# One six-layer kernel: norms in two parts, attention's products in another order, a shorter rank product, and products with the identity in TensorE's waits

### What is the reference?

```python
x = x + cross_attention_0(layernorm(x), ctx_1024, ...)   # 16 heads, each over 2048 context rows
x = x + ssd_scan(layernorm(x), ...)                      # projection, conv, chunked scan, gate, projection
x = x + top1_experts_relu(layernorm(x), ...)             # 8 experts, 512 -> 2048 -> 512
x = x + cross_attention_1(layernorm(x), ctx_1024, ...)   # causal mask, 16 heads
x = x + self_attention(layernorm(x), ...)                # 16 heads, column 0 of the probabilities handled apart
x = x + top1_experts_silu(layernorm(x), ...)             # 8 experts, 512 -> 256 -> 512

# the routing of an expert layer
gate_logits = jnp.einsum('bsd,ed->bse', x, gate_w) + gate_b + expert_bias
top_idx = jnp.argmax(gate_logits, axis=-1)
```

### What does the change do?

Four things.

1. A norm is done in parts: n0 and n1 in blocks (0, 1) and (2, 3), n2, n4 and n5 in blocks (0, 1, 2) and (3), n3 in one part as before. The first part is normalized, and its blocks transposed and copied, before the later blocks' outputs are added.
2. In a head of the first attention, the transposes of the third and fourth quarter of the probabilities come right after the projection of K, and the four products with V come together after the first projection of V (one of them ahead of it at the first head of a batch), where they were interleaved with the transposes and projections.
3. `rank_products` makes the same five prefix sums from 6 wider products, where there were 14 small ones.
4. `keep_clock` puts products of the identity with the constant table `rows` (128 x 512, float32) into the bank that is written next, in these waits, with their number: norm n1 ahead of block 2 (4), the first scan output of block 0 (2), the first gated transpose (8), n2, n4 and n5 ahead of block 3 (2 each), each rank product (2 each), after the first experts' loop (1), ahead of n3 (7), and the first transposes of the self attention's probabilities (5). Their results are overwritten.

```diff
+        def norm_parts(n):
+            if n == 3:
+                return (range(0, B),)
+            return (range(0, 2), range(2, B)) if n < 2 else (range(0, B - 1), range(B - 1, B))
...
-            def std(n):
-                act.wait_ge(var_ready[n], 1)
-                act.activation(small[:, 1], small[:, 0], ACT.Sqrt).then_inc(std_ready[n], 1)
+            def std(n, part):
+                own = slice(norm_parts(n)[part].start, norm_parts(n)[part].stop)
+                act.wait_ge(var_ready[n], part + 1)
+                act.activation(small[:, 1, own], small[:, 0, own], ACT.Sqrt).then_inc(std_ready[n], 1)
+
+            def norm_turned(tiles, n, dst):
+                for part, own in enumerate(norm_parts(n)):
+                    std(n, part)
+                    for b in own:
+                        turn_read_one(tiles, NORMS[n], dst, b)
...
-            def layernorm(n, with_stats=True):
...
+            def normalize(n, part):
+                own = norm_parts(n)[part]
+                c = slice(own.start, own.stop)
+                for b in own:
+                    ins = dve.bn_aggr(mv[:, b], stats[:, b])
+                step(ins)
+                dve.tensor_scalar(small[:, 0, c], mv[:, c, 1], EPS, None, ALU.add).then_inc(var_ready[n], 1)
+                dve.wait_ge(std_ready[n], part + 1)
+                rsqrt(small[:, 0, c], small[:, 1, c], small[:, 2, c])
+                for b in own:
+                    dve.tensor_scalar(xn[:, b], X[:, b], mv[:, b, 0:1], small[:, 1, b:b + 1],
+                                      ALU.subtract, ALU.mult).then_inc(xn_ready[n], 1)
...
-            def add_output(tiles, st, bias=None):
+            def add_output(tiles, st, n, bias=None):
...
+                for part, own in enumerate(norm_parts(n)):
+                    for b in own:
+                        tiles.wait_ready(dve, (st, b))
+                        ins = dve.tensor_tensor(X[:, b], ps[:, tiles.bank((st, b))], X[:, b], ALU.add)
+                        ins.then_inc(tiles.read["dve"], 1)
+                        if b > own.start:
+                            tiles.wait_read(dve, (st, b - 1))
+                            dve.bn_stats(stats[:, b - 1], X[:, b - 1])
+                    tiles.wait_read(dve, (st, own.stop - 1))
+                    step(dve.bn_stats(stats[:, own.stop - 1], X[:, own.stop - 1]))
+                    normalize(n, part)
...
         def _(pe):
-            def turn(tiles, st, src, wait):
+            def keep_clock(bank, products):
+
+                for _ in range(products):
+                    pe.matmul(ps[:, bank], ident[:], rows[:, 0:512], start=True, stop=True, skip_group_check=True)
+
+            def turn(tiles, st, src, wait, idle=()):
 
                 for b in range(B):
+                    tiles.wait_free(pe, (st, "turn", b))
+                    if b in idle:
+                        keep_clock(tiles.bank((st, "turn", b)), idle[b])
                     wait(b)
-                    tiles.wait_free(pe, (st, "turn", b))
...
                 if before:
-                    values(s - 1, i - 1, n + (i - 1) // 4, 0)
                     turn_probs(s - 1, 2)
-                    values(s - 1, i - 1, n + (i - 1) // 4, 1)
                     turn_probs(s - 1, 3)
+                ahead = 1 if before and i % H == 0 else 0
+                for q in range(ahead):
+                    values(s - 1, i - 1, n + (i - 1) // 4, q)
                 if vt:
                     pe.wait_ge(k_read, s + (NZB + 1))
                     project_v(tile + 1, vt[0], pair)
                 if before:
-                    values(s - 1, i - 1, n + (i - 1) // 4, 2)
+                    for q in range(ahead, 4):
+                        values(s - 1, i - 1, n + (i - 1) // 4, q)
                 if len(vt) > 1:
                     wait_v(v0 + 1)
                     project_v(tile + 2, vt[1], pair)
-                if before:
-                    values(s - 1, i - 1, n + (i - 1) // 4, 3)
...
-            turn(tiles2, "n1", xn, lambda b: pe.wait_ge(xn_ready[1], b + 1))
+            pe.wait_ge(rows_loaded, 16)
+            turn(tiles2, "n1", xn, lambda b: pe.wait_ge(xn_ready[1], b + 1), {2: 4})
...
                 if n % 4 == 3:
+                    if b == 0:
+                        tiles2.wait_free(pe, ("y", 0, 0))
+                        keep_clock(tiles2.bank(("y", 0, 0)), 2)
...
+            tiles2.wait_free(pe, ("gturn", 0, 0))
+            keep_clock(tiles2.bank(("gturn", 0, 0)), 8)
...
-            turn(tiles2, "n2", xn, lambda b: pe.wait_ge(xn_ready[2], b + 1))
+            turn(tiles2, "n2", xn, lambda b: pe.wait_ge(xn_ready[2], b + 1), {3: 2})
...
             def rank_products(tiles, l):
 
+                tiles.wait_free(pe, "rank")
+                keep_clock(tiles.bank("rank"), 2)
                 pe.wait_ge(onehot_ready[l], 1)
-                tiles.wait_free(pe, "rank")
-                for b in range(B + 1):
-                    out_b = ps[:, tiles.bank("rank"), b * E:(b + 1) * E]
-                    for n in range(min(b, B - 1) + 1):
-                        ins = pe.matmul(out_b, upper[:] if n == b else ones[:], onehot[:, n],
-                                        start=(n == 0), stop=(n == min(b, B - 1)))
+                R = ps[:, tiles.bank("rank"), 0:(B + 1) * E].rearrange("p (b e) -> p b e", b=B + 1)
+                pe.matmul(R[:, 0], upper[:], onehot[:, 0], start=True, stop=True, skip_group_check=True)
+                for n in range(B):
+                    ins = pe.matmul(R[:, n + 1:], ones[:], onehot[:, n:n + 1].to_broadcast([P, B - n, E]),
+                                    start=(n == 0), stop=(n == B - 1), skip_group_check=True)
+                    if n == 0:
+                        pe.matmul(R[:, 1:B], upper[:], onehot[:, 1:], start=False, stop=False, skip_group_check=True)
...
+            keep_clock(0, 1)
             combine(0, 0)
             pe.wait_ge(xg_ready[0], TILES + 1)
+            keep_clock(0, 7)
...
-                turn(tiles3, "n" + st, xn, lambda b: pe.wait_ge(xn_ready[norm], b + 1))
+                turn(tiles3, "n" + st, xn, lambda b: pe.wait_ge(xn_ready[norm], b + 1), {3: 2} if st == "4" else ())
...
                 def turns(b):
+                    if st == "4" and b == 0:
+                        tiles3.wait_free(pe, ("t" + st, b, 0))
+                        keep_clock(tiles3.bank(("t" + st, b, 0)), 5)
...
-            turn(tiles3, "n5", xn, lambda b: pe.wait_ge(xn_ready[5], b + 1))
+            turn(tiles3, "n5", xn, lambda b: pe.wait_ge(xn_ready[5], b + 1), {3: 2})
```

More of the change, by code:

```diff
@@ L745, in turn_read_one @@
                                ACT.Copy).then_inc(tiles.read["act"], 1)
-            std(0)
-            turn_read(tiles1, "n0", xnT0)
+            norm_turned(tiles1, 0, xnT0)
             act.wait_ge(w_loaded, 16)
@@ L822, in _ @@
             turn_read(tiles2, "a0", xnT)
-            std(1)
-            turn_read(tiles2, "n1", xnT)
+            norm_turned(tiles2, 1, xnT)
             act.wait_ge(pad_zero, 1)
@@ L877, in _ @@
                                    ACT.Copy).then_inc(tiles2.read["act"], 1)
-            std(2)
-            turn_read(tiles2, "n2", xnT)
+            norm_turned(tiles2, 2, xnT)
             tiles2.wait_ready(act, "oneT")
@@ L915, in small_attention @@
             def small_attention(st, norm, kbias, wait_w):
-                std(norm)
-                turn_read(tiles3, "n" + st, xnT)
+                norm_turned(tiles3, norm, xnT)
                 for m in range(G):
@@ L979, in _ @@
             small_attention("4", 4, "bk2", 9)
-            std(5)
-            turn_read(tiles3, "n5", xnT)
+            norm_turned(tiles3, 5, xnT)
             act.wait_ge(choice_ready, 1)
@@ L1029, in add_expert_output, with layernorm @@
                     dve.wait_ge(y_added[l], b + 1)
-            def layernorm(n, with_stats=True):
-                if with_stats:
-                    for b in range(B):
+            def normalize(n, part):
[10 more added lines that the diff above has]
+                                      ALU.subtract, ALU.mult).then_inc(xn_ready[n], 1)
+            def layernorm(n):
+                for part, own in enumerate(norm_parts(n)):
+                    for b in own:
                         if n == 0:
@@ L1164, in _ @@
             dve.wait_ge(masks_made, 9)
-            add_output(tiles2, "o0", "bo0")
-            layernorm(1, with_stats=False)
+            add_output(tiles2, "o0", 1, "bo0")
             preb = pre.rearrange("p m (b t) -> p m b t", b=B)
@@ L1276, in _ @@
                                          ALU.mult, ALU.mult).then_inc(gated_ready, 1)
-            add_output(tiles2, "mo")
-            layernorm(2, with_stats=False)
+            add_output(tiles2, "mo", 2)
             def gating(tiles, st, bias):
@@ L1431, in small_attention @@
             def small_attention(st, norm, qbias, vbias, obias):
-                layernorm(norm, with_stats=(st == "3"))
```

(11 more changed lines are left out.)

### What does the profiler show before the change?

One profiled execution on the slowest core, in us unless ns is written; L12 is line 12 of the kernel. 1 busy time (PEld: TensorE's weight loads), 2 busy tenths in 40 slices (PEclk: granted clock), 3 DMA queues, 4 the chain that ended last, 5 costly groups with the idle time before them and its releaser, 6 DMA issues.

```text
span 1588.3 us, 26502 instructions
## 1 busy us (share of the span) xinstructions
PE 1474.8 (93%) x10360; PEld 1089.0 (69%) x10360; DVE 763.8 (48%) x1182; ACT 596.4 (38%) x1091; POOL 216.3 (14%) x368
## 2 busy tenths in 40 slices
PE   7999999999999999999798789999999979797797
PEld 4877577766777577765444747999999935444576
DVE  5234644445344544444475822555555534527422
ACT  4144534445344533444234311544444403424111
POOL 4211420115111321110003001000000102203100
PEclk9999999999999999999899886999999989999799
DMA  5150401022011400115100051799999740210075
GB/s 227 27 206 23 135 18 28 23 80 79 17 25 28 133 21 21 28 27 213 60 1 0 35 210 55 281 350 343 350 340 353 257 185 1 92 68 1 20 285 178
DMA packets 46793, 191.61 MB, mean 121 GB/s; under 512 B 8040, under 2 KB 8168, under 8 KB 31344
## 3 DMA queue, kind: packets, MB, share of 16 engines
q1 hardware_dynamic: 45424, 186.13, 32.6%
q0 software_dynamic: 1280, 4.20, 0.8%
HBM read 158.31 MB, written 15.20 MB: 109 GB/s over the span
## 4 chain that ended last, share of the span: by engine, by line
PE 83%; DVE 7%; ACT 3%; issue 2%; POOL 2%; SPq 2%; DMA 2%; DVEq 0%; ACTq 0%; POOLq 0%
PE ps L1603 10%; PE ps L1867 10%; PE ps L1605 10%; PE ps L1604 10%; PE ps L1575 8%; PE ps L1649 8%; PE ps L1567 7%; PE ps L1640 6%; PE ps L1660 4%; PE ps L2006 2%; POOL arena L715 2%; PE ps L1559 1%; ACT probs L773 1%; PE ps L2016 1%; DMA arena<-tokens_at 1%
## 5 line engine op out<-in xcount | busy, mean ns | idle before, releaser
L1102 DVE TENSOR_REDUCE negmax<-ps 128x1 f32<-128x1024 f32 x128 | 151.4, 1221 | 65.4 <-PE ps L1640 65.3
L1110 DVE COPY probsT<-ps 128x512 f32<-128x512 f32 x128 | 87.9, 687 | 176.2 <-PE ps L1649 175.8
L1867 PEld LDWEIGHTS ps<-arena,w1q 128*128 128x128 f32 x1408 | 163.8, 193 | 3.3 <-issue 0.8
L1867 PE MATMUL ps<-arena,w1q 128*128 128x128 f32 x1408 | 164.2, 277 | 0.0
L1649 PEld LDWEIGHTS ps<-ident,probs 128*128 128x128 f32 x1024 | 111.0, 143 | 74.9 <-issue 74.5
L1649 PE MATMUL ps<-ident,probs 128*128 128x128 f32 x1024 | 157.4, 288 | 0.1
L1603 PE MATMUL ps<-w_hi,ctx_hi 128*128 128x256 f32 x512 | 149.5, 292 | 7.8 <-DVE V L1094 7.0
L773 ACT ACTIVATE probs<-ps,negmax 128x1024 f32<-128x1024 f32 x128 | 141.6, 1113 | 19.2 <-PE ps L1649 19.2
L1605 PE MATMUL ps<-w_hi,ctx_lo 128*128 128x256 f32 x512 | 144.8, 283 | 0.0
L1604 PE MATMUL ps<-w_lo,ctx_hi 128*128 128x256 f32 x512 | 144.8, 283 | 0.0
L1405 DVE TENSOR_TENSOR w_lo<-arena,w_hi 128x2048 fp32r<-128x2048 f32 x44 | 100.9, 2293 | 86.4 <-ACT w_hi L891 86.4
(11 more groups left out here) (248 smaller groups left out, 2388.2 us busy)
## 6 DMA issues: line engine op xcount, KB each, us to landing
w1q<-in_w SPq DMA_DIRECT2D x44, 1026.0 KB, 7.5
arena<-in_w SPq DMA_DIRECT2D x44, 1024.0 KB, 9.5
ctx_raw<-in_ctxT SPq DMA_DIRECT2D x16, 1024.0 KB, 4.8
K_rows<-K_tile SPq DMA_DIRECT2D x256, 64.0 KB, 2.0
tokens_at<-zeros SPq DMA_DIRECT2D x24, 256.0 KB, 3.5
arena<-in_wg SPq DMA_DIRECT2D x11, 512.0 KB, 4.3
arena<-in_wu SPq DMA_DIRECT2D x11, 512.0 KB, 5.3
arena<-in_wd SPq DMA_DIRECT2D x11, 512.0 KB, 6.4
```

Source lines behind the costliest of these rows:

```text
L1102: ins = dve.tensor_reduce(negmax[:, i % 2, 1 + c:2 + c], ps[:, 2 * c:2 * c + 2], AX.XY, ALU.max)
L1867: ins = pe.matmul(ps[:, q % 2, m * P:(m + 1) * P], w1q[q][:, k * FQ + m * P:k * FQ + (m + 1) * P], xg[:, k], start=(k == 0), stop=(k == KD ...
```

### What were the times without the change?

| | |
|---|---|
| time, median of 3 runs | 1587.29 us (1581.87 to 1589.53) |
| the profiled execution's own time, and its span | 1590.19 us, 1588.3 us |
| busy: TensorE, VectorE, ScalarE, GpSimd | 93%, 48%, 38%, 14% |
| mean granted TensorE clock | 0.958 of full speed |
| chain of waits that ended last: TensorE, VectorE, ScalarE | 83%, 7%, 3% of the span |
| TensorE waits for the norm's `xn` (L1559) | 33.5 us, 6 times, longest 10.1 |
| TensorE waits for the gated scan output (L1796) | 7.2 us, once |
| TensorE waits for the scaled probabilities of the small attentions (L1935) | 11.9 us, 17 times, longest 5.5 |
| TensorE waits for the one-hot matrix (L1814) | 3.9 us, twice |

### What was expected?

TensorE, busy 93% of the span, was taken to bound the kernel. Attention 14, norms 12, rank 9 and clock 19 us sum to 54, less 3 for late fillers, giving 1536 us, between 1519 and 1556.

### Did it help?

Faster: a run takes 2.8% less time than it did.

The changed kernel takes 1541.89 us (median of 4 runs, 1535.04 to 1545.08) against 1587.7 us before (1581.87 to 1589.53): a ratio of 0.9716, 95% interval 0.969 to 0.9742, or 45.8 us less. The profiled execution after took 1535.04 us, the fastest of its four, and the one before 1590.19 us, so the two traces differ by 55 us where the medians differ by 46. The remaining three runs after had a mean granted clock of 0.968 to 0.974, the profiled one 0.979.

The account below looks back on a forecast made before the run.

Parts of the forecast that it names:

- The attention: First attention: pooling the V products and the transposes saves about 0.2 us in each of 64 heads, plus some waits: 14 us.
- The norms: At n1, n2, n4 and n5: with only one or two blocks behind the wait, about 3 us go at each: 12 us.
- The rank: In both routings: six products for fourteen take about 1.5 us instead of 6.0, so 4.5 us twice: 9 us.
- Identity products that end too late: In the filled waits: fillers that end after what they wait for take 3 us off the saving.
- The clock: After filled waits: full clock saves about 6 us from n2 (gate's products 7.00 to 3.5), 13 us elsewhere, together 19.
- The case on the other side: Whole kernel: clock falls anyway, 37 products run some 18 us beyond waits, heads stall, 1600 us; slower had chance 0.02.

### Why was the prediction right?

The sum held, 1536 us forecast and 1541.9 measured, with two steps of it wrong in opposite ways: the attention was worth nearly twice what it was put at, and the other three parts together half. That the two errors cancel is luck; the direction and the kinds of gain were foreseen.

Taken along one path by ratios to the kernel before, on a base of 1588 us: the new order alone 0.984, 25.4 us; norms in parts and the shorter rank on top 0.9776, 10.2 us; the identity products on top of those 0.9716, 9.5 us. The main cause of the measured gain is thus the new order of transposes and V products in the first attention, 25 of 45 us. Each ratio carries 0.3 to 0.5% of its own, so the split is good to some 6 to 8 us; the traces narrow it.

- **The attention, put at 14 us.** This term was mis-sized: the new order alone made the kernel 25 us faster, and the trace of the first attention shortens by 25.0 us (766.6 to 741.6), although 27 us of it ran at half clock against 20 before. The prediction took one pairing of V products, 0.43 twice against 0.64, as 0.2 us a head, and a little for waits. But a head with one projection of V goes from three groups of V products to one and from 10.41 to about 10.0 us: 0.28 of that is the V products themselves, the rest the transposes (0.05) and the last projection before a group (0.09). A head with two projections, which had four groups, goes from 14.11 to 13.08. Twelve such heads gave some 11 of the 25 us. Heads without a projection gain up to 0.9 us, and six of the twenty nothing. Reading one kind of head and one pair was the error.
- **Groups, and one wait.** That the groups count is shown by the heads with one projection. Nearly all of them wait for nothing before or after, and they gain 0.4 us when three groups become one; in the kernel in which only the transposes were paired, where the groups stay as many, they gained nothing (10.46 us). That kernel was 8 us faster, where the whole order gave 25. In the heads with two projections 0.43 of the 1.03 us is another thing: the second projection no longer waits for VectorE to take the first out of PSUM (7.0 us in 12 waits before, 3.1 in 3 with the new order). So some 4 of the 25 us are a wait, which the forecast did not name.
- **What a group costs.** The products with V use 32 of TensorE's columns at a time (128*32 in the rows), their neighbours all 128. The Trainium skill, "TensorEngine Tiling (Array Packing)", section "Key Properties", says that changing the tiling mode, not just the tile, drains TensorE. The trace fits that: before, the weight loads stand idle around each group, as in the rows below. From start to start eight V instructions take 0.36 us, sixteen 0.58 and thirty-two 1.01, so each further eight cost about 0.22 and a group by itself about 0.14 more; this is an estimate from these three. What a single change costs apart from the group's own work, no run here isolates.

Weight loads of TensorE in the kernel before, around two single groups of V products:

```profile
304.62 0.16 PEld L1660 LDWEIGHTS ps<-probsT,V 128*32 128x32 f32 x8 [0.35 <-issue]
304.97 0.42 PEld L1649 LDWEIGHTS ps<-ident,probs 128*128 128x128 f32 x4 [0.20 <-issue]
305.56 0.16 PEld L1660 LDWEIGHTS ps<-probsT,V 128*32 128x32 f32 x8 [0.17 <-issue]
305.92 0.42 PEld L1649 LDWEIGHTS ps<-ident,probs 128*128 128x128 f32 x4 [0.20 <-issue]
```

Ahead of each of these four lines there are 0.17 to 0.35 us without a weight load, and the loads of a whole group take 0.16.

- **Norms, rank and clock, put at 12, 9 and 19 us.** The mechanisms are all in the traces, but the terms overlap, and the sum counted the overlap more than once. The norms' transposes took 3.68 us and the rank 6.0 us because they ran at half clock. With the clock held, by the identity products alone, they took 2.08 and 3.0 us, and then parts of norms and fewer rank products save less; whoever removes them first leaves less work for the clock to speed up. The identity products show it best: alone on the kernel before they gave 18 us, close to the 19 forecast, and on top of the other parts 9.5. Together these three gave 20 us, where the forecast had 40 less 3.
- **The norms, put at 3 us each, four times.** Without identity products the way from the last product ahead of a norm to the first behind it shrank by 3.5 us at n2, 2.9 at n4, 2.1 at n5, and only 0.3 at n1, where half of the blocks still stand behind a wait of 4.05 us: 8.8 us. With the clock held in the waits, putting the norms back whole cost 1.9 us by the times, unresolved, and some 6.3 us by the trace, not 12.
- **The rank, put at 6.0 less 1.5 us, twice.** The 6.0 us of the old rank were at half clock, and 1.5 us is near what six products take at full (1.3 us). At half clock both, it is 6.0 against 2.54, so 3.5 us; the rest belongs to the clock, which had a term of its own. Put back alone in the changed kernel, the old rank cost 6 us by the times, with intervals that overlap, and 10 us by the lengths of the two routings (30.9 against 23.8 and 24.7 against 21.8), near the 9 forecast, because there the clock stayed at half through it.
- **Slow stretches move rather than go.** With the new order, norms in parts and the short rank but no identity products, the waits at the norms fell but the mean clock did not rise (0.958, as before). Beyond the first attention 102 us ran at half clock, 113 before; in the changed kernel it is 44. The second routing's way from gate to rank grew from 5.9 to 9.0 us, as the gate's products now ran at half clock (6.99 us where they had 3.98), which gave back 3.1 us of what these two parts save.
- **Identity products that end too late, put at 3 us.** Right. In the second routing the one-hot matrix was ready at 1439.84 us, and the rank began at 1441.40, after the products below: 1.6 us lost. In the first it was ready at 929.20 and the rank began at 930.39, 1.2 us more. In the changed kernel, the timeline of TensorE:

```profile
1433.04 4.96 PE L1600 MATMUL ps<-cols,xnT 128*128 128x8 f32 x32 [0.69 <-ACT xnT L758]
1437.85 3.76 PE L1574 MATMUL ps<-rows,ident 128*128 128x512 f32 x4
1441.40 0.43 PE L1844 MATMUL ps<-onehot,upper 128*128 128x8 f32 x2
```

and the stretch of the two products (busy of PE, PEld, DVE, ACT, POOL, then granted clock, DMA share, GB/s), at half clock:

```profile
1437.00:1441.00 4.00, 4.00 (x9) 2.34 (x10) 2.46 (x11) 0.21 (x1) 0.00 (x0) 0.50 0.00 0
```

- **The clock.** The forecast that it would mostly hold was right: a mean of 0.958 over 1588 us is 133 us at 1.2 GHz, one of 0.979 over 1533 us is 64 us. Without the identity products but with all else it was 0.958 again, so they, and hardly the shorter waits, hold it. One step failed: at n2 the forecast had the gate's products at 3.5 us and 6 us saved from there on. They took 5.40, and the identity products shortened gate and routing by 2.8 us (26.6 to 23.8). The Trainium skill, "TensorE: Matmul & The Clock Gate", section "HAM oscillation", says that a wait between batches of products can put TensorE back to its cold clock, so that the next batch starts slow. The trace of the kernel before agrees: 27 us at half clock from the wait at n2 on. By it, filling the waits would have freed the routing too, and there the runs differ: with the wait at n2 filled, the clock still fell during the gate's products (0.69 from 921 to 927 us).
- **The case on the other side**, in which the clock falls all the same and the products run over to 1600 us, did not come: the identity products alone were 18 us faster.

### What carries over to other kernels?

Count the groups in which products of another tile shape stand between full ones, for each kind of loop body, and put them together: 2 or 3 groups fewer in most of 64 heads, with some 4 us of waits that went too, were worth 25 us of 1588 here. Read every kind of loop body before multiplying: the gain per head ran from nothing to 1.03 us. When several parts of a change act on the same slow stretch, price the first, then price the next on what is left; a sum of terms each taken against the old trace counts the overlap twice, and so does a difference between a time at half clock and one at full. Filling waits with products raises the clock, but check that the filler ends before what it waits for even when it runs at half clock.

### What did the runs show of the hardware that was not expected?

The clock also falls where no wait of TensorE is long. In the changed kernel, inside the first attention:

```profile
360.00:370.00 10.00, 8.74 (x55) 5.58 (x55) 6.30 (x7) 5.14 (x9) 7.63 (x18) 0.68 0.39 131
```

Such stretches cost this trace and that of before about the same, some 20 us at half clock in the first attention, but not in the same places (before: at 110, 370, 711 and 731 us). The places are not just any. In the eight traces of this case the clock falls 37 times inside the first attention: in each trace once at 106 to 110 us, where the scores wait up to 1.5 us at a time for a DMA that brings `K_rows`, and otherwise always among the heads without a projection of V or less than 3 us behind the last of them. Those are the heads whose scores and V products wait for copies and exponentials, 0.3 to 0.8 us at a time. Whether these waits are the cause was not tried. The stretches are a likely part of why runs of one kernel lie up to 10 us apart: after the change, the run at a mean clock of 0.979 took 1535.0 us and the one at 0.968 took 1543.9 us.

The clock also fell during the gate's products after n2, although the wait ahead of them had been filled and had passed at full clock, and in the second routing in the same place (4.96 us for products that took 3.98 in the kernel before). In all four kernels with identity products it fell 1.1 to 2.2 us after the first gate's products had begun, though TensorE is shown busy throughout them. What TensorE must do to keep it there was left open.
